# Keeping the transposed image by units of four groups instead of two

## What was changed

A unit of the ring is four groups (GB) instead of two, so that the ring of eight slots holds two units instead of four, and the DRAM tensor is laid out by blocks of four groups. A unit is still written by two transfers; each is of 512 KB in contiguous pieces of 4 KB, where it was 256 KB in pieces of 2 KB. A slot waits for its own unit of four to have landed, and a unit is handed over when its fourth group has been centred.

```diff
-        t_dram = nc.dram_tensor("x_transposed", (P, NG // 2, 2, 2, PAIRS), FP32, kind="Internal").ap()
+        t_dram = nc.dram_tensor("x_transposed", (P, NB, 2, GB, PAIRS), FP32, kind="Internal").ap()
...
-        xt_kept = [sem(f"xt_kept{i}") for i in range(XTS // 2)]
+        xt_kept = [sem(f"xt_kept{i}") for i in range(XTS // GB)]
...
         def f_rows(g):
-            return xt_pairs[:, g // 2 % (XTS // 2), :, g % 2 * PAIRS:(g % 2 + 1) * PAIRS]
+            return xt_units[:, g // GB % (XTS // GB), :, g % GB * PAIRS:(g % GB + 1) * PAIRS]
...
         def keep(sp, m):
 
-            reach(sp, f_even, m + 1)
-            reach(sp, f_odd, m + 1)
+            reach(sp, f_even, GB // 2 * (m + 1))
+            reach(sp, f_odd, GB // 2 * (m + 1))
             for u in range(2):
                 part = slice(u * P // 2, (u + 1) * P // 2)
-                sp.dma_start(t_rows[:, :, m, u, :], xt_pairs[part, m % (XTS // 2), :, :])\
-                  .then_inc(xt_kept[m % (XTS // 2)], 16)
+                sp.dma_start(t_rows[:, :, m, u, :], xt_units[part, m % (XTS // GB), :, :])\
+                  .then_inc(xt_kept[m % (XTS // GB)], 16)
...
         def residual_of(j, i):
-            return residual[j % QUADS][:, i // 2 * 2:i // 2 * 2 + 2, :].rearrange("p a w -> p (a w)")\
-                .rearrange("p (u x) -> p u x", u=2)[:, :, i % 2 * PAIRS:(i % 2 + 1) * PAIRS]
+            return residual[j % QUADS].rearrange("p g w -> p (g w)")\
+                .rearrange("p (u g i) -> p u g i", u=2, g=GB)[:, :, i, :]
...
         def wait_kept(eng, g):
             if g >= XTS:
-                reach(eng, xt_kept[g // 2 % (XTS // 2)], KEPT * (g // XTS))
+                reach(eng, xt_kept[g // GB % (XTS // GB)], KEPT * (g // XTS))
...
                             if following is not None and n + 1 < STEPS:
-                                while 2 * kept + 1 < forward_groups(n).stop:
+                                while GB * kept + GB <= forward_groups(n).stop:
                                     keep(sp, kept)
                                     kept += 1
                     if following is not None:
                         for k in range(2):
-                            for _ in range(2):
-                                keep(sp, kept)
-                                kept += 1
+                            keep(sp, kept)
+                            kept += 1
                             reach(sp, c_product, STEPS)
                             load_a(sp, k)
-                        while kept < NG // 2:
+                        while kept < NB:
                             keep(sp, kept)
                             kept += 1
```

More of the change, by code:

```diff
@@ L143, in build @@
         stat_in = (stage[:, :, :, :].rearrange("p a b w -> p (a b w)"), xt[:, :, :].rearrange("p a w -> p (a w)"))
-        xt_pairs = xt[:, :, :].rearrange("p (m a) w -> p m (a w)", a=2).rearrange("p m (r x) -> p m r x", r=2)
+        xt_units = xt[:, :, :].rearrange("p (m a) w -> p m (a w)", a=GB).rearrange("p m (r x) -> p m r x", r=2)
         con = sb("constants", [P, CONST_N])
@@ L502, in keep @@
         def keep(sp, m):
-            reach(sp, f_even, m + 1)
-            reach(sp, f_odd, m + 1)
+            reach(sp, f_even, GB // 2 * (m + 1))
+            reach(sp, f_odd, GB // 2 * (m + 1))
             for u in range(2):
                 part = slice(u * P // 2, (u + 1) * P // 2)
-                sp.dma_start(t_rows[:, :, m, u, :], xt_pairs[part, m % (XTS // 2), :, :])\
-                  .then_inc(xt_kept[m % (XTS // 2)], 16)
+                sp.dma_start(t_rows[:, :, m, u, :], xt_units[part, m % (XTS // GB), :, :])\
+                  .then_inc(xt_kept[m % (XTS // GB)], 16)
         KEPT = 16 * 2
         def all_kept(eng):
-            for i in range(XTS // 2):
+            for i in range(XTS // GB):
                 reach(eng, xt_kept[i], KEPT * (NG // XTS))
@@ L519, in restage @@
             sp.dma_start(residual[j % QUADS].rearrange("p g w -> p (g w)"),
-                         t_dram[:, GB // 2 * j:GB // 2 * (j + 1), :, :, :].rearrange("p m u g i -> p (m u g i)"))\
+                         t_dram[:, j, :, :, :].rearrange("p u g i -> p (u g i)"))\
               .then_inc(restage_in[j % QUADS], 16)
@@ L631, in _ @@
                 load_a(sp, 1)
-                for m in range(NG // 2):
+                for m in range(NB):
                     keep(sp, m)
```

## The computation

```python
x = x + _L0_conv_ref(_gn(x), L0_conv_weight)   # DCT over channels, 512x512 product per channel, DCT back
x = x + _L1_conv_ref(_gn(x), L1_conv_filters, L1_conv_bias)   # 3x3 convolution, 16 channels

# _L0_conv_ref
Ahat = jnp.einsum('Ddc,kc->Ddk', weight, M)
Xhat = jnp.einsum('Ndnc,kc->Ndnk', x, M)
Chat = jnp.einsum('Ddk,Ndnk->NDnk', Ahat, Xhat)
out = jnp.einsum('NDnk,kc->NDnc', Chat, M)
```

## Baseline

| | |
|---|---|
| median of three runs | 3959.09 us |
| profiled execution, its own time | 3965.28 us |
| span of its profile | 3963.5 us |
| mean granted clock of TensorE | 0.976 |
| TensorE busy | 3713.5 us (94%) |
| VectorE, ScalarE busy | 2480.3 us (63%), 1726.3 us (44%) |
| DMA | 264,898 packets, 829.34 MB, mean 209 GB/s |
| kept transfers (L508) | 512 of 256 KB, median 4.5 us from issue to landing |
| stores of the output (L763) | 240 of 512 KB, median 4.2 us from issue to landing |
| ScalarE's centring (L597) waits for TensorE | 195.5 us, 205 times |
| VectorE's centring (L612) waits for TensorE | 4.2 us, 3 times |

### One profiled run, no edit

The page is one execution under the profiler, slowest core; times in us unless marked ns, Lnnn a source line. Parts: engine busy times, 40 slices in busy tenths (PEclk is TensorE's granted clock), DMA queues, the critical chain, the costliest instruction groups (busy, mean ns, idle before and its releaser), DMA issues. The chain is left out here.

```text
span 3963.5 us, 100745 instructions
## 1 busy us (share of the span) xinstructions
PE 3713.5 (94%) x44214; PEld 2704.6 (68%) x44214; DVE 2480.3 (63%) x3911; ACT 1726.3 (44%) x2722; POOL 0.2 (0%) x4
## 2 busy tenths in 40 slices
PE   3799989999899999999899998999989999999989
PEld 2484579746796459955699456984679645895559
DVE  6754687447774397744976468754777439772296
ACT  3551267313672147611575025730367214761156
POOL 0000000000000000000000000000000000000000
PEclk9899989999999999999999999999999999999999
DMA  7876447754577447765478644775547754673334
GB/s 275 281 205 233 179 146 260 258 203 181 173 260 258 183 149 237 255 256 191 139 246 277 235 172 138 259 267 210 191 160 258 258 199 149 223 260 128 148 112 158
DMA packets 264898, 829.34 MB, mean 209 GB/s; under 512 B 31888, under 2 KB 35984, under 8 KB 240912
## 3 DMA queue, kind: packets, MB, share of 16 engines
q1 hardware_dynamic: 261904, 822.82, 60.2%
q10 hardware_dynamic: 2560, 0.08, 0.0%
HBM read 537.58 MB, written 285.21 MB: 208 GB/s over the span
## 5 line engine op out<-in xcount | busy, mean ns | idle before, releaser
L808 PE MATMUL banks<-image,arena 128*128 128x512 f16 (+1 forms) x6864 | 1336.2, 358 | 18.3 <-PEq L726 14.1
L808 PEld LDWEIGHTS banks<-image,arena 128*128 128x128 f16 x6864 | 673.9, 98 | 679.9 <-issue 22.6
L891 PE MATMUL banks<-taps_hi,arena 128*128 128x96 f16 (+2 forms) x9216 | 608.3, 205 | 56.8 <-DVE stage L1089 23.6
L966 DVE COPY image<-banks 128x512 f32<-128x512 f32 x120 | 83.0, 692 | 842.2 <-PE banks L808 842.2
L891 PEld LDWEIGHTS banks<-taps_hi,arena 128*128 128x128 f16 x9216 | 535.2, 100 | 66.0 <-issue 58.7
L926 ACT ACTIVATE image<-banks 128x512 f32<-128x512 f32 x120 | 71.7, 597 | 1144.3 <-PE banks L808 1144.3
L891 PE MATMUL banks<-taps_lo,arena 128*128 128x96 f16 (+2 forms) x4608 | 553.3, 205 | 4.8 <-issue 4.8
L582 PE MATMUL banks<-dct_scaled,transposed 128*128 128x128 f32 x4096 | 542.8, 276 | 2.6 <-DVE image L621 2.6
L1073 DVE TENSOR_TENSOR arena<-image,arena 128x512 f16<-128x512 f32 x512 | 353.8, 694 | 284.2 <-ACT image L949 284.0
L856 PE MATMUL banks<-transposed,idct_scaled 128*128 128x512 f32 x1024 | 520.3, 594 | 0.0
L582 PEld LDWEIGHTS banks<-dct_scaled,transposed 128*128 128x128 f32 x4096 | 498.6, 192 | 4.9 <-issue 4.9
(11 more groups left out here) (109 smaller groups left out, 4324.6 us busy)
## 6 DMA issues: line engine op xcount, KB each, us to landing
image<-in_x SPq DMA_DIRECT2D x256, 512.0 KB, 6.2
arena<-a_split SPq DMA_DIRECT2D x256, 512.0 KB, 4.7
x_transposed<-transposed SPq DMA_DIRECT2D x512, 256.0 KB, 4.5
out<-stage SPq DMA_DIRECT2D x240, 512.0 KB, 4.2
arena<-x_transposed SPq DMA_DIRECT2D x72, 1024.0 KB, 4.8
stage<-in_x SPq DMA_DIRECT2D x28, 2048.0 KB, 7.7
transposed<-in_x SPq DMA_DIRECT2D x28, 2048.0 KB, 7.7
stage<-x_transposed SPq DMA_DIRECT2D x56, 1024.0 KB, 4.9
```

What stands on the lines that cost most here:

```text
L808: last = nc.tensor.matmul(bank, a_ring[:, k % 2, c, w_part, o * P:(o + 1) * P], Z16[:, part, c, x_part, k, :], start=(c == 0 and w_part == ...
L891: nc.tensor.matmul(banks[r][:, at * C:(at + hi - lo) * C], h_ring[:, g % HSLOTS, s, u, at_row:at_row + P], t_part[:, r, lo * C:hi * C], st ...
```

## On the chip

| | before | after |
|---|---|---|
| median | 3960.48 us (4 runs, 3957.62 to 3965.35) | 4008.68 us (4 runs, 4001.66 to 4017.61) |
| profiled execution, span | 3963.5 us | 4009.9 us |
| TensorE busy | 3713.5 us | 3730.4 us |
| ScalarE's centring waits for a transfer | none | 32.5 us, 17 times |
| DMA packets, megabytes | 264,898, 829.34 | 228,031, 829.30 |

What follows compares the result with a forecast made beforehand. TensorE was taken to bound the kernel, busy 94% of the span. Losses of 9 (tails), 1 (first forward stage) and 1.5 us (its end) summed to about 11 us: 3970 us, range 3956 to 3985.

Steps and rivals of the forecast that it cites:

- The direction, and the wait for a slot as its reason: Whole kernel: slots return four groups after hand-over instead of six, so engines wait; slower by over 0.2%, chance 0.58.
- The tails: Last ten groups of seven convolutions: group 60 waits for unit 52 to 55, about 9 us in all.
- The landing of 1 MB: Two 512 KB transfers queued together land in about 5.5 to 6 us, if 4 KB pieces help a little.
- The middle of the convolutions: Steps last some 6.5 us, two lie between hand-over and reuse: no wait, nothing added to the sum.
- The first forward stage: Reuse comes 5.2 us after hand-over; the missing 0.3 to 0.8 us mostly absorbed by four banks, 1 us in all.
- its end: The first forward stage ends waiting for the last unit; twice the bytes add about 1.5 us.
- The gain at the stage ends: Fewer issues in the queue before each stage's end save some 0.4 us, taken off each tail's loss.

## Looking back

### Why the prediction was wrong

The main cause of the 48 us: the groups are handed over in units of 1 MB at every fourth group instead of 512 KB at every second. With the hand-over by pairs put back, in 256 KB transfers with pieces of 2 KB, and the new layout and the release by fours kept, the kernel took 3961.1 us, 1.0006 times the kernel before (0.9992 to 1.0021). The late, large portions cost in two ways. ScalarE waits for slots, most of all in the tails, which are the last ten groups (54 to 63) that run behind each convolution. And TensorE idles more in the middle of the convolutions, where nothing waits for a slot. A third unit of four in the ring, which removes the waits alone, left the kernel at 3990.2 us; late hand-over in four transfers of 256 KB with pieces of 2 KB, which leaves the waits, left it at 3990.6 us. Each cure alone is worth 14 us against the kernel before that ran beside it, and 18 us by the medians.

- **The direction, and the wait for a slot as its reason: right.** The prediction held that TensorE bounds the kernel, and that with two units slots come up for reuse too soon after their hand-over. ScalarE waited for a transfer 17 times for 32.5 us where it had never waited. With a third unit these waits were gone, the seven tails went from 124.0 back to 99.9 us and the first forward stage from 91.4 to 86.5.

- **The tails: mis-sized, 9 us forecast, 24.2 measured.** The prediction looked at group 60 alone, which had 4.0 us after the issue of the unit of groups 52 to 55. For all units before it, it counted on two steps of 6.5 us each between hand-over and reuse. The last steps are short: the queue's stores of the last convolution steps before the change follow each other in 6.0, 3.2 and 3.1 us. So the unit 48 to 51, issued at 1216.01 in the second image, had 4.9 us until group 56 was due by the timing before the change, and took 7.3: ScalarE centred the group at 1223.34 after an idle time of 2.78 us. This wait stands in all seven tails. Group 60, with its 4.0 us, was late as well: in the three tails that ran at full clock it was centred 7.0 us after its unit's issue. The two delays overlap and are not added, and these tails took 17.0 us instead of 14.3. Splitting the unit 52 to 55 alone brought such tails to 16.4 to 16.6 us only, and all seven to 120.3, which shows that the first wait was elsewhere.

- **The landing of 1 MB: 5.5 to 6 us forecast, about 7 measured in the tails.** A 512 KB transfer took 5.8 us even in the first forward stage, where each of 256 KB had taken 3.2, on a queue that was no less full (77.4% of the engines' time against 78.3%). The forecast counted on the pieces of 4 KB to help a little. They did not: in that stretch the queue moved 14.45 MB with them and 16.14 MB before, so that a byte took a tenth more of the engines' time. With three units and four transfers of 256 KB in both kernels it was 70.6% for 15.41 MB with pieces of 2 KB and 83.5% for 15.58 MB with pieces of 4 KB.

- **The clock: left out.** A stall of TensorE can be paid twice. Before the change the end of the second image ran at a granted clock of 1.00. After it TensorE first stood still for 1.12 us, until group 56 was centred, and then 3.4 us ran at 0.50, the lower of the two levels (1.2 GHz); the mean over 22 us was 0.92. Four of the seven tails had such a stretch. Three of them took 18.0 or 18.1 us and the fourth, whose first wait was 0.9 us longer, 19.0, against 17.0 in the three others. So the clock makes some 4 of the 24.2 us. As the stall was the same in six of the seven, the profile does not show why the clock fell in some only. The Trainium skill's page "TensorE: Matmul & The Clock Gate", section "What's actually happening", gives 1.2 GHz for an idle array and 2.4 GHz for a busy one; the trace agrees, with 0.50 and 1.00 as the granted clock.

- **The middle of the convolutions, "no wait" and therefore no cost: this step failed.** There was indeed no wait for a slot, but the steps 6 to 32, those with a forward part, took 1170.1 us in seven images instead of 1151.0. The prediction took it that DMA traffic off the critical path cannot move the end. From step 7 on the difference is 16.0 us. TensorE's idle gaps over 0.1 us hold 9.3 of it (17.2 us before, 26.5 after; the gaps over 0.8 us went from 5 to 14), and the lower clock about 5.7 (15.7 us at 0.50 instead of 4.3). Two of the six stretches at the lower clock stand right behind such a gap, the other four near the start of the forward part. The profile names no releaser for the gaps, only "issue". What ends them can be read from the packets of 16 KB on the instruction queue: in both kernels the median gap of over 0.3 us ended 1.4 us after such a packet had landed, with 1.26 to 1.61 us for the middle eight in ten after the change, while the packets come some 6 us apart. One such gap, and the clock right after it (1.84 us of idling ended at 1181.30; the instruction packet had landed at 1179.77):

```profile
1181.30 0.23 PE L899 MATMUL banks<-taps_hi,arena 64*128 64x96 f16 x1 [1.84 <-issue]
```

```profile
1181.30:1184.70 3.40, 3.40 (x28) 3.34 (x28) 1.28 (x1) 0.69 (x1) 0.00 (x0) 0.50 0.59 213
```

  The Trainium skill's page "Runtime: NRT & Kernel Launch", section "Instruction fetch mechanics", says that instructions come in blocks of 16 KiB by DMA and that the crossing is mostly hidden. The trace agrees: the block size with the 352 packets of 16 KB, and "mostly" with 33 gaps of over 0.3 us for 189 such packets in the steps 7 to 32. It is not wholly hidden, and the rest is what grew (25 gaps before). The page "DMA: Bandwidth & Descriptors" of the Trainium skill, section "Queues, rings and completion order", says that an engine serves its queues in turn, a whole packet of several descriptors at a time; by that rule larger descriptors make an instruction block wait longer. No run shows the turns themselves, but the runs agree in direction: with the hand-over just as late but pieces of 2 KB in transfers of 256 KB the steps 6 to 32 took 1145.2 us and the kernel 3990.6.

- **The first forward stage: 1 us forecast for its waits, 4.5 measured; 1.5 forecast for its end, 2.4 measured.** The prediction let four banks of each kind absorb most of the missing time. They did not: ten of the fourteen reuses of a unit made ScalarE wait there, 12.1 us in all.

- **The gain at the stage ends: 0.4 us each forecast, 0.2 measured** (8.3 us in sum before, 7.1 after), and most of that stands at one of the seven.

What stays open: why TensorE's instructions come later, and how the cost in the middle divides between the size of a piece and that of a transfer. With three units and transfers of 256 KB the steps 6 to 32 took 1143.8 us with pieces of 2 KB and 1155.2 with pieces of 4 KB, and 1166.0 with transfers of 512 KB and pieces of 4 KB; these are single profiles, and the kernels with pairs (1140.4) and before (1151.0), which have the same transfers and steps, differ by 11 us themselves. Also, the timed median with three units lies 34 us above before, while the profiles locate only some 20; the profiled execution with three units was the fastest of its four, that of the kernel before the slowest of its four. That an instruction block is held up in the DMA engines is read from when it lands; its time in the queue was not seen.

### What to carry to other kernels

Before coarsening a ring, find the shortest distance between hand-over and reuse over the whole program, first and last steps included, and set it against the landing time of the new unit behind whatever else the queue holds at that point. Hand over as soon as a part is ready even if the release is coarse: the hand-over by pairs, in transfers and pieces of half the size, gave back all 48 us here. Fewer and larger transfers are no gain in themselves where DMA is not the limit, and traffic that nothing waits for can still go with more idle time of the engine that sets the time, here some 10 us of gaps that ended just after a block of instructions had landed.

### What the runs showed of the hardware

- TensorE's idle time before matmuls marked "issue" ended 1.4 us (median) after a 16 KB packet of the instruction queue had landed, in gaps of up to 1.8 us after the change. In the steps 7 to 32 there were 189 such packets and 33 gaps of over 0.3 us.
- Stores from SBUF to DRAM in pieces of 4 KB took more time of the DMA engines per byte than in pieces of 2 KB, in the first forward stage: 77.4% of 78 us for 14.45 MB against 78.3% for 16.14 MB, and 83.5% for 15.58 MB against 70.6% for 15.41 MB. Transfers of 256 KB and 512 KB over the same queue took 3.2 and 5.8 us to land.
- The same stall of TensorE was followed by 3.4 us at half the clock in four of seven tails, which took about 1 us longer by it (18.0 against 17.0 us).
- Issuing is not free at a barrier: four transfers instead of two behind the last group cost about 2.2 us at each stage end (25.1 against 9.6 us in seven), and of the products behind them 31.7 us ran at the lower clock instead of 15.1.
